# The router's exponential: a power of e on GpSimd in place of ScalarE's tanh and three VectorE operations

### What does this kernel compute?

```python
def _L0_ffn_ref(x, router_w, router_b, w1, b1, w2, b2, sw1, sb1, sw2, sb2):
    E, K, H = (64, 8, 32)
    xf = x.reshape(-1, d_)
    probs = jax.nn.softmax(xf @ router_w + router_b, axis=-1)
    tw, ti = jax.lax.top_k(probs, K)
    tw = tw / jnp.sum(tw, axis=-1, keepdims=True)

    def body(acc, p):
        W1, B1, W2, B2, e = p
        h = jax.nn.silu(xf @ W1 + B1) @ W2 + B2
        cw = jnp.sum(jnp.where(ti == e, tw, 0.0), axis=-1)
        return (acc + cw[:, None] * h, None)
...
```

### What was edited?

With z the logits less their maximum, the kernel before forms exp(z) as (1 + t) / (1 - t) with t = tanh(z/2): tanh on ScalarE, and 1 - t, its reciprocal and the product on VectorE. The kernel after raises e to the power z in one operation on GpSimd, which reads a column of e's broadcast over 256 columns. The step stands in the same slot (-7); `choose` stays at -5, and `reciprocal` (-6) is gone. Seven steps instead of ten count on `route_step`.

```diff
@@ -100,8 +101,8 @@
-    "logits": -10, "low": -9, "maxima": -9, "replace": -8, "below_max": -8, "tanh": -7,
-    "reciprocal": -6, "choose": -5, "scale": -4, "gateT": -3,
+    "logits": -10, "low": -9, "maxima": -9, "replace": -8, "below_max": -8, "exp": -7,
+    "choose": -5, "scale": -4, "gateT": -3,
...
+            nc.gpsimd.memset(euler[:], math.e)
...
@@ -446,6 +448,11 @@
+                    for c in due(s, task, "exp"):
+                        q = job(i, c)
+                        pool.wait_ge(route_step, q * ROUTE + 3)
+                        nc.gpsimd.tensor_tensor(expz[:], euler[:].rearrange("p (k e) -> p k e", e=1).broadcast_to([P, G, NE]),
+                                                lg[:, 0], ALU.pow).then_inc(gexp_ready, 1)
...
@@ -556,10 +563,6 @@
-                    for c in due(s, task, "tanh"):
-                        q = job(i, c)
-                        act.wait_ge(route_step, q * ROUTE + 3)
-                        nc.scalar.activation(th[:], lg[:, 0], ACT.Tanh, scale=0.5).then_inc(gexp_ready, 1)
...
@@ -741,24 +744,16 @@
-                    for c in due(s, task, "reciprocal"):
+                    for c in due(s, task, "choose"):
                         dve.wait_ge(gexp_ready, job(i, c) + 1)
-                        nc.vector.tensor_scalar(den[:], th[:], -1.0, 1.0, ALU.mult, ALU.add).then_inc(route_step, 1)
-                        dve.wait_ge(route_step, job(i, c) * ROUTE + 4)
-                        nc.vector.reciprocal(den[:], den[:]).then_inc(route_step, 1)
-                    for c in due(s, task, "choose"):
-                        r = job(i, c) * ROUTE
-                        dve.wait_ge(route_step, r + 5)
-                        nc.vector.scalar_tensor_tensor(gate[:], th[:], 1.0, den[:], ALU.add, ALU.mult).then_inc(route_step, 1)
-                        dve.wait_ge(route_step, r + 6)
-                        nc.vector.scalar_tensor_tensor(gate[:], lg[:, 1], LOWEST, gate[:], ALU.is_le, ALU.mult).then_inc(route_step, 1)
+                        nc.vector.scalar_tensor_tensor(gate[:], lg[:, 1], LOWEST, expz[:], ALU.is_le, ALU.mult).then_inc(route_step, 1)
...
```

More of the change, by code:

```diff
@@ L1 @@
+import math
 from contextlib import ExitStack
@@ L228, in program @@
         top = sb("top", [P, G, 8])
-        th = sb("th", [P, G, NE])
-        den = sb("den", [P, G, NE])
+        euler = sb("euler", [P, 1])
+        expz = sb("expz", [P, G, NE])
         gsum = sb("gsum", [P, G])
@@ L292, in program @@
         spread_in = [sem(f"spread_in{i}") for i in range(NGB)]
-        ROUTE = 10
+        ROUTE = 7
         ffn_loads = [(b1[:], B1), (b2[:], B2), (sb2[:], SB2), (rw[:], RW),
@@ L743, in stages @@
                         nc.vector.tensor_tensor(lg[:, 0], lg[:, 0], per_token(top[:, :, 0:1], NE), ALU.subtract).then_inc(route_step, 1)
-                    for c in due(s, task, "reciprocal"):
+                    for c in due(s, task, "choose"):
                         dve.wait_ge(gexp_ready, job(i, c) + 1)
-                        nc.vector.tensor_scalar(den[:], th[:], -1.0, 1.0, ALU.mult, ALU.add).then_inc(route_step, 1)
-                        dve.wait_ge(route_step, job(i, c) * ROUTE + 4)
-                        nc.vector.reciprocal(den[:], den[:]).then_inc(route_step, 1)
-                    for c in due(s, task, "choose"):
-                        r = job(i, c) * ROUTE
-                        dve.wait_ge(route_step, r + 5)
-                        nc.vector.scalar_tensor_tensor(gate[:], th[:], 1.0, den[:], ALU.add, ALU.mult).then_inc(route_step, 1)
-                        dve.wait_ge(route_step, r + 6)
-                        nc.vector.scalar_tensor_tensor(gate[:], lg[:, 1], LOWEST, gate[:], ALU.is_le, ALU.mult).then_inc(route_step, 1)
+                        nc.vector.scalar_tensor_tensor(gate[:], lg[:, 1], LOWEST, expz[:], ALU.is_le, ALU.mult).then_inc(route_step, 1)
                     for c in due(s, task, "scale"):
                         r = job(i, c) * ROUTE
-                        dve.wait_ge(route_step, r + 7)
+                        dve.wait_ge(route_step, r + 4)
                         nc.vector.tensor_reduce(gsum[:], gate[:], AX_X, ALU.add).then_inc(route_step, 1)
-                        dve.wait_ge(route_step, r + 8)
+                        dve.wait_ge(route_step, r + 5)
                         nc.vector.reciprocal(ginv[:], gsum[:]).then_inc(route_step, 1)
-                        dve.wait_ge(route_step, r + 9)
+                        dve.wait_ge(route_step, r + 6)
                         nc.vector.tensor_tensor(gate[:], gate[:], per_token(ginv[:].rearrange("p (k o) -> p k o", o=1), NE), ALU.mult).then_inc(route_step, 1)
```

### What did one profiled run look like?

One profiled execution on the slowest core, in us unless ns is written; L12 is line 12 of the kernel. 1 busy time (PEld: TensorE's weight loads), 2 busy tenths in 40 slices (PEclk: granted clock), 3 DMA queues, 4 the chain that ended last, 5 costly groups with the idle time before them and its releaser, 6 DMA issues.

```text
span 786.2 us, 10206 instructions
## 1 busy us (share of the span) xinstructions
PE 715.5 (91%) x2848; PEld 462.7 (59%) x2848; DVE 560.5 (71%) x1761; ACT 461.6 (59%) x1205; POOL 220.4 (28%) x193
## 2 busy tenths in 40 slices
PE   2899998479999898989999999999999999999997
PEld 1445544257657465656657566666575657576764
DVE  1677776447677869696958895788677968785642
ACT  0355455156647576665657765676566657666663
POOL 1234341013323223232322331332223222333321
PEclk9999999789999999999999999999999999999999
DMA  6610000064927190918265456546564655568390
GB/s 245 155 28 13 13 14 0 0 147 97 199 67 155 22 200 1 191 30 170 52 129 106 108 113 129 106 96 126 107 128 102 120 113 122 109 126 173 88 208 13
DMA packets 53511, 81.08 MB, mean 103 GB/s; under 512 B 6162, under 2 KB 18900, under 8 KB 53076
## 3 DMA queue, kind: packets, MB, share of 16 engines
q1 hardware_dynamic: 53172, 78.99, 47.4%
q10 hardware_dynamic: 288, 1.51, 0.5%
HBM read 76.28 MB, written 4.19 MB: 102 GB/s over the span
## 4 chain that ended last, share of the span: by engine, by line
PE 58%; DVE 20%; issue 10%; ACT 6%; POOL 4%; DMA 2%; POOLq 0%; SPq 0%; DVEq 0%
PE bank L885 11%; PE bank L897 7%; PE bank L899 6%; PE bank L898 6%; DVE hid L678 5%; PE bank L787 4%; PE bank L819 4%; PE bank L882 3%; DVE u L696 3%; PE bank L802 3%; PE bank L876 3%; PE bank L877 3%; ACT bank L528 2%; PE bank L887 2%; PE bank L963 2%
## 5 line engine op out<-in xcount | busy, mean ns | idle before, releaser
L457 POOL TENSOR_TENSOR hid_lo<-hid,hid_hi 128x512 fp32r<-128x512 f32 x112 | 145.3, 1297 | 397.5 <-ACT hid_hi L537 397.5
L528 ACT ACTIVATE bank<-bank,b 128x512 f32<-128x512 f32 x256 | 167.2, 653 | 99.3 <-PE bank L899 98.3
L678 DVE TENSOR_TENSOR hid<-bank,spread 128x512 f32<-128x512 f32 x256 | 174.7, 683 | 37.2 <-ACT bank L528 26.5
L897 PE MATMUL bank<-xh,w1l 128*128 128x512 f32 x320 | 169.5, 530 | 5.7 <-DVE hid L678 5.5
L696 DVE SCALAR_TENSOR_TENSOR u<-st,aexp,bank 128x2 f32<-128x2 f32 x512 | 106.6, 208 | 82.0 <-ACT st L541 80.6
L541 ACT ACTIVATE st<-u 128x2 f32<-128x2 f32 x512 | 103.9, 203 | 101.8 <-DVE u L696 100.8
L885 PE MATMUL bank<-hid,w 128*128 128x512 f32 x320 | 163.3, 592 | 0.0
L899 PE MATMUL bank<-xh,w1h 128*128 128x512 f32 x320 | 127.8, 399 | 0.0
L898 PE MATMUL bank<-xl,w1h 128*128 128x512 f32 x320 | 127.3, 398 | 0.0
L537 ACT CAST hid_hi<-hid 128x512 fp32r<-128x512 f32 x160 | 97.2, 607 | 0.0
L897 PEld LDWEIGHTS bank<-xh,w1l 128*128 128x128 f32 x320 | 61.3, 192 | 49.1 <-issue 23.2
(11 more groups left out here) (92 smaller groups left out, 895.6 us busy)
## 6 DMA issues: line engine op xcount, KB each, us to landing
spread<-gates SPq DMA_DIRECT2D x256, 256.0 KB, 9.6
w<-W SPq DMA_DIRECT2D x2, 1280.0 KB, 7.4
xin<-X SPq DMA_DIRECT2D x8, 256.0 KB, 2.8
res<-X SPq DMA_DIRECT2D x16, 128.0 KB, 3.6
gates<-gateT SPq DMA_DIRECT2D x16, 128.0 KB, 2.2
out<-res SPq DMA_DIRECT2D x16, 128.0 KB, 4.1
rope<-ropes ACTq DMA_DIRECT2D x1, 1024.0 KB, 5.2
dtab<-Dtab ACTq DMA_DIRECT2D x1, 448.0 KB, 6.4
```

The source lines that it names most:

```text
L457: nc.gpsimd.tensor_tensor(hid_lo[:, n % NPB], hid[:, n % NSB], hid_hi[:, n % NPB].bitcast(F32), ALU.subtract).then_inc(lo_pool, 1)
L528: nc.scalar.activation(act_out, hid_ps[n % NHP][:], ACT.Silu, bias=b1[:, j:j + 1]).then_inc(silu_ready, 1)
L678: nc.vector.tensor_tensor(hid[:, n % NSB], hid_ps[n % NHP][:], spread[:, r // GC % NGB, r % GC], ALU.mult).then_inc(gated_ready, 1)
L897: nc.tensor.matmul(first[:], w1l[:, cols], xh[q % 2][:], start=True, stop=False)
```

### How fast was the old version?

| | before |
|---|---|
| time, median of 3 runs | 789.19 us (788.8 to 789.63) |
| profiled execution | 788.0 us, span 786.2 us |
| mean granted TensorE clock | 0.981 |
| PE (matmul) busy | 715.5 us, 91% |
| DVE (VectorE) busy | 560.5 us, 71% |
| ACT (ScalarE) busy | 461.6 us, 59% |
| POOL (GpSimd) busy | 220.4 us, 28% |

### Did it help?

The edit cost 78.3% of the run time.

| | before | after |
|---|---|---|
| time, median | 789.0 us (4 runs, 788.51 to 789.63) | 1406.82 us (4 runs, 1405.58 to 1408.22) |
| profiled execution, its span | 788.0 us, 786.2 us | 1408.22 us, 1405.5 us |
| PE busy | 715.5 us | 745.7 us |
| DVE busy | 560.5 us | 543.7 us |
| POOL busy | 220.4 us | 877.2 us |

The kernel takes 1.783 times as long, 95% interval 1.7799 to 1.7861: 617.8 us more.

What follows compares the result with a forecast made beforehand. TensorE was taken to bound the kernel, its matmuls filling 91% of the span. Delay of 16 x (9 - 1.9) = 114 us against a 20 us gain was put at about +92 us: 880 us, range 770 to 1590.

Steps and rivals of the forecast that it cites:

- the power's duration: 128x256 power on GpSimd, once in each of 16 jobs: about 9 us, the middle between 1 to 2 us and 65 us.
- The split that gave the 53 us: Power on GpSimd going by columns above a fixed 0.18 us, subtraction at 2.2 ns a column: 53 us a job.
- The room of 1.9 us: GpSimd, from the exponential's start at 430.6 until it is next wanted at 432.5 for a low part TensorE consumes.
- the prediction's rule: GpSimd works in order: the power delays the low part, and TensorE with it, by all beyond 1.9 us.
- its case for a faster kernel: Power nearly all fixed cost, under 3 us; low part slips at most 1 us; 774 us; chance of faster 0.27.
- The gain of 20 us: TensorE takes back at most about its 15.4 us of waiting, plus a little from less crowded gating products.
- the 13 waits for the gates: TensorE waiting for the last gate product in 13 jobs: 15.4 us in all, median given as 2.5 us.
- the 2.54 us a job: VectorE work the change removes from each job: 0.35 + 1.75 + 0.44 us, 40.6 us in all.
- the two holds: Low part behind the power on GpSimd, consumed by TensorE at 433.8, carried the loss; VectorE's choice came at 435.3.

### Why the direction was right and the size wrong

The main cause of the measured time, 1406.82 us against 789.0 us, is that a power of 128x256 on GpSimd takes 41.14 us, sixteen times, and that the schedule hides almost none of it (3.3 us in the job that is under way 700 us into the kernel after). With a multiply in the power's place, which leaves the exponential out, the kernel took 770.63 us, so the power costs 636 us beyond a plain operation.

- **The step that failed: the power's duration, put at about 9 us.** The prediction had one price, 1013 ns for four columns, and two readings of it: all fixed (1 to 2 us for 256 columns) or by columns (65 us, or 53 us above a fixed 0.18 us). It took the middle on the argument that a power is many dependent steps and "some of it surely overlaps", which no row showed; so it forecast some 92 us more, and 617.8 us were measured. It goes by columns: 4, 64 and 256 columns took 1.01, 10.53 and 41.14 us, 159 ns a column above 0.4 us. The rows before had the power at one size only; but four columns of it at the price of nearly 400 columns of a subtraction (512 in 1.30 us) were a sign that its columns are dear, and nothing in the rows spoke for a fixed cost of that size. The split that gave the 53 us, 0.18 us fixed and 2.2 ns a column for a subtraction, no run shows: the subtraction of 512 columns (1.30 us) and the multiply of 256 (0.62 us) both cost 2.4 to 2.5 ns a column, and of the power 0.4 us are fixed. The power took 66 times the multiply, so the rate of a plain operation must not be carried to it. The Trainium skill, "GPSIMD Engine Reference", section "3.1 Elementwise — side-by-side cycle accounting", counts about 2.6 cycles per element for a two-input operation. By that, and the 1.2 GHz of the page's specifications, 256 columns are an estimated 0.55 us, and the multiply measured here, 0.62 us, comes near it.
- **The room of 1.9 us held nearly.** GpSimd works in order, and the next low part of the hidden units, which TensorE needs, was said to slip by all of the power beyond 1.9 us. In the job at 700 us the power and the low part behind it take 41.13 + 1.26 us, and TensorE stands for 39.10 us, so 3.3 us are hidden; without the power the low part would have taken 1.26 us of them, which leaves 2.0 us of room. The power that nobody reads, added to the kernel before, cost 609 us, or 38.1 us a job; the prediction's rule gives 41.26 - 1.9 = 39.4 us. Over all jobs TensorE's long waits grew by 605.8 us against the multiply's run, 37.9 us a job, where the rule gives 41.14 - 1.9 = 39.2 us.
- **With the measured power the sum comes near, in part by luck.** 16 x (41.14 - 1.9) - 20 = 608 us more than 789 us is 1397 us; 1406.82 us was measured. Two errors nearly cancel: the rule's waits, 628 us, are 22 us longer than the 605.8 us measured, and 32 us of slower matmuls (below) are not in it. In the prediction's own sum 114 - 20 is 94 and not 92, which makes 883 us, and its case for a faster kernel, 774 us, goes with a low part that slips by 0.3 us a job; the slip of 1 us that it allows gives 785 us.
- **The gain of 20 us held**, as the 19 us won with the multiply in the power's place (770.63 against 789.86 us) show. TensorE's wait for the gates fell from 15.4 to 4.3 us and its wait for a copy on ScalarE from 4.9 to 1.4 us; the rest of the 19 us was not traced to a line. The 2.5 us that was read as the median of the 13 waits for the gates is the longest of them, and their mean is 1.2 us; the 20 us rested on their sum. Nor was VectorE relieved by the 2.54 us a job that were taken off its list: its busy time fell from 560.5 to 535.4 us, 1.6 us a job, in part because the choice of the experts took 0.97 us instead of 0.43 us beside GpSimd's work.
- **Only one of the two holds was seen as binding.** The prediction put the loss on the low part behind the power and left VectorE's wait for the exponential aside, as it came later. With all low parts on VectorE the kernel still took 1379.26 us, as VectorE stood for 585.3 us at the choice of the experts. At 41 us a call, moving the low parts away gives back 28 of the 618 us.
- **A term that was not foreseen: the clock after each stop.** In the job at 700 us TensorE was granted 0.54 while it stood, 0.50 (1.2 GHz) for the first 4.4 us after, and 1.00 (2.4 GHz) ten microseconds after the power's end. Its busy time is 745.7 us against 713.7 us with the multiply: 32 us, 2 us a job. The 636 us are then accounted for: TensorE's long waits are 572.3 + 43.6 us against 5.8 + 4.3 us with the multiply, 605.8 us more, and the 32 us of slower matmuls make 637.8 us.

### What carries over to other kernels?

An operation on an idle engine is priced by its own rows at two sizes; with one size only, a function that is dear on a few columns is to be priced by its columns until something shows that it is not. On an engine that works in order, ask what stands behind the new operation and how soon it is needed, for that room, not the engine's idle share (GpSimd was idle for 72% of the span), is what hides it. When both the queue behind an operation and the reader of its result run out of room, mending one of them gives back next to nothing.

### What did the runs show of the hardware?

- The choice of the experts on VectorE, 128x256 with two inputs in SBUF, is slowed by some work on GpSimd and not by other. In the kernel before and with all low parts on VectorE it ran beside nothing on GpSimd and took 0.43 us. In the kernel after 15 of the 16 start 0.06 to 0.07 us after a subtraction of 128x512 on GpSimd, run beside it and take 1.48 us; the first has no subtraction beside it and takes 0.42 us. In the kernel before with an unread power added, all 16 ran while the 41 us power was under way, and took 0.42 to 0.43 us. The Trainium skill, "GPSIMD Engine Reference", section "1. Specifications", says that GpSimd's SBUF interface is shared with VectorE and that they contend when a VectorE instruction has two SBUF inputs, as this one does. The trace agrees for the subtraction, with 1.48 us against 0.43 us, and differs for the power, beside which 0.42 us was measured; there the measurement decides. In the run with the unread power:

```profile
687.70 41.25 POOL L460 TENSOR_TENSOR spare<-base,power 128x256 f32<-128x256 f32 x1
...
692.27 0.42 DVE L766 SCALAR_TENSOR_TENSOR gate<-lg,gate 128x256 f32<-128x256 f32 x1
```

- A stop of 7 to 8.5 us cost TensorE as much slow work afterwards as one of 39 us: its busy time is 745.2 us with the power on 64 columns and 745.7 us with 256, against 713.7 us with a multiply. In a job of the run with 64 columns the granted clock was 0.52 in the 4.3 us after a stop of 7.2 us and 1.00 in the next 5 us; after the stop of 39.1 us it was 0.50 for 4.4 us and 0.96 in the next 5 us.
- A power of 128x256 on GpSimd took 41.14 us with a broadcast base and the logits as exponents, and 41.26 us with two full tiles of constant values; a multiply of the same size took 0.62 us.
